# Four tiles of x ahead of Wv, their values made in four banks part by part

## The diff under test

Tiles 1 to 3 are requested without a wait, and Wv when tile 2 has landed; tiles 4 and 5 wait for parts 2 and 3 of Wv. `K1` begins with the transposes of tiles 0 to 3, then the four values of these tiles; `first_values` makes them part of Wv by part, with one open bank for each tile. From tile 4 on the order is as before. VectorE's order is now the list `XORDER`, and `rstd` stands at other places in ScalarE's order. The number of matmuls, transposes, copies and bytes is unchanged.

```diff
--- before.py
+++ after.py
@@ -115,12 +115,12 @@
 KS["t", 7] = _k + 1
 
 
-K1 = []
-for _n0 in range(16):
+AHEAD = 4
+K1 = [("t", _n0, _y) for _n0 in range(AHEAD) for _y in range(2)]
+K1 += [("v", _n0, 0) for _n0 in range(AHEAD)]
+for _n0 in range(AHEAD, 16):
     K1 += [("t", _n0, 0), ("t", _n0, 1)]
-    if _n0 <= 1:
-        K1.append(("v", _n0, 0))
-    elif _n0 >= 3:
+    if _n0 > AHEAD:
         K1.append(("v", _n0 - 1, 0))
 K1.append(("v", 15, 0))
 I1 = {e: i for i, e in enumerate(K1)}
@@ -136,7 +136,11 @@
     return sum(1 for e in HX[:n] if e[0] == "k")
 
 
-SERIAL = 2
+XORDER = [("s", 0), ("h", 0), ("s", 1), ("s", 2), ("h", 1), ("s", 3), ("h", 2), ("h", 3), ("s", 4), ("h", 4),
+          ("s", 5)]
+for _n0 in range(6, 16):
+    XORDER += [("s", _n0), ("h", _n0 - 1)]
+XORDER.append(("h", 15))
 NXT = 5
 NK1 = len(K1)
 
@@ -417,8 +421,8 @@
                         in_=x_in[0, :, 512 * j:512 * (j + 1)]).then_inc(d_x0[j], 16)
         q.dma_start(out=ident.ap(), in_=id16[:, :]).then_inc(d_id, 16)
         for n in range(1, 16):
-            if n <= 3:
-                q.wait_ge(d_wv[n], 16)
+            if AHEAD <= n <= AHEAD + 1:
+                q.wait_ge(d_wv[n - AHEAD + 2], 16)
             if n >= NXT:
                 q.wait_ge(v_h1t, n - NXT + 1)
             q.dma_start(out=xt[n % NXT].ap(), in_=x_in[n, :, :]).then_inc(d_xt[n % NXT], 16)
@@ -454,7 +458,7 @@
 
         g.memset(eps_sb.ap(), EPS).then_inc(g_const, 1)
         g.memset(ones.ap(), 1.0).then_inc(g_const, 1)
-        g.wait_ge(d_x0[0], 16)
+        g.wait_ge(d_xt[2], 16)
         for c in range(4):
             load_wv(c)
         for m in range(4):
@@ -513,10 +517,27 @@
 
 
     def tensor_program(t):
+        def first_values(i):
+            for part in range(4):
+                t.wait_ge(d_wv[part], 16)
+                for x in range(AHEAD):
+                    if part == 0:
+                        t.wait_ge(a_k1, max(i + x - 7, I1["t", x, 1] + 1))
+                    for c in range(4 * part, 4 * part + 4):
+                        mm = t.matmul(bank((i + x) % 8), h1own.ap()[:, c * 1024 + x * 128:c * 1024 + (x + 1) * 128],
+                                      wvb.ap()[:, c * 512:(c + 1) * 512],
+                                      start=(c == 0), stop=(c == 15), skip_group_check=True)
+                    if part == 3:
+                        mm.then_inc(p_k1, 1)
+
         t.wait_ge(d_id, 16)
         for i, (kind, x, y) in enumerate(K1):
             bk = bank(i % 8)
             bk_hf = ps_hf[:, 1024 * (i % 8):1024 * (i % 8 + 1)]
+            if kind == "v" and x < AHEAD:
+                if x == 0:
+                    first_values(i)
+                continue
             if i >= 8:
                 t.wait_ge(a_k1, i - 7)
             if kind == "t":
@@ -529,8 +550,6 @@
                 t.wait_ge(a_k1, I1["t", x, 1] + 1)
                 src, at = (h1own, x) if x < 8 else (h1oth, x - 8)
                 for c in range(16):
-                    if x == 0 and c % 4 == 0:
-                        t.wait_ge(d_wv[c // 4], 16)
                     mm = t.matmul(bk, src.ap()[:, c * 1024 + at * 128:c * 1024 + (at + 1) * 128],
                                   wvb.ap()[:, c * 512:(c + 1) * 512],
                                   start=(c == 0), stop=(c == 15), skip_group_check=True)
@@ -941,13 +960,11 @@
             v.tensor_scalar(h1t[n % 2].ap(), xt[n % NXT].ap(), b2.ap()[:, 0:1], rs.ap(),
                             ALU.subtract, ALU.mult).then_inc(v_h1t, 1)
 
-        for n in range(16):
-            x_stats(n)
-            if n < SERIAL:
+        for kind, n in XORDER:
+            if kind == "s":
+                x_stats(n)
+            else:
                 h1_rows(n)
-            elif n > SERIAL:
-                h1_rows(n - 1)
-        h1_rows(15)
 
         def mixtures(i):
 
@@ -1427,17 +1444,18 @@
         rstd(a, 0)
         for i, (kind, x, y) in enumerate(K1):
             bk = bank(i % 8)
-            if kind == "t" and y == 0 and SERIAL <= x < 15:
-                a.wait_ge(v_h1t, x)
-                rstd(a, x + 1)
+            if kind == "t" and y == 0 and x != 3 and x < 15:
+                k = x if x == AHEAD else x + 1
+                if k >= 2:
+                    a.wait_ge(v_h1t, k - 1)
+                rstd(a, k)
             a.wait_ge(p_k1, i + 1)
             if kind == "t":
                 dst, at = (h1own, x) if x < 8 else (h1oth, x - 8)
                 a.copy(_ap(dst, y * 8192 + at * 128, [[16384, 128], [1024, 8], [1, 128]]),
                        ps_hf[:, 1024 * (i % 8):1024 * (i % 8 + 1)]).then_inc(a_k1, 1)
-                if y == 1 and x < SERIAL:
-                    if x >= 1:
-                        a.wait_ge(v_h1t, x)
+                if y == 1 and x == AHEAD:
+                    a.wait_ge(v_h1t, x)
                     rstd(a, x + 1)
             else:
                 a.copy(vt.ap()[:, x * 512:(x + 1) * 512], bk).then_inc(a_k1, 1)
```

## What the kernel has to compute

```python
def _L0_attn_ref(x, Wq, Wk, Wv, Wo):       # 16 heads of 128, 4 of keys and values, window 1024, 4 sinks
    q, k, v = x @ Wq.T, x @ Wk.T, x @ Wv.T  # then split into heads
    att = softmax(where(mask, q . k * scale, -inf))
    return (att @ v).reshape(b, t, c) @ Wo.T

def _L0_ffn_ref(h, w_gate_up, w_down):
    gate, up = split(h @ w_gate_up.T)
    return (silu(gate) * up) @ w_down.T

x = L0_attn_x                               # 4 x 2048 x 2048, float32
x = x + layernorm(_L0_attn_ref(layernorm(x), Wq, Wk, Wv, Wo))
x = x + layernorm(_L0_ffn_ref(layernorm(x), w_gate_up, w_down))
```

## Where the time went without the edit

| | us |
|---|---|
| median of 3 runs | 1673.85 (1673.49 to 1674.45) |
| the profiled execution, its own time | 1674.19 |
| its span on the slowest core, core 3 | 1672.6 |
| spans of the 8 cores | 1668.5 to 1672.6 |
| TensorE busy | 1629.6 (97%) |
| VectorE busy | 1073.5 (64%) |
| ScalarE busy | 611.8 (37%) |

### Profiler output for the unedited kernel

How to read it: one execution, slowest core, us unless ns; L and a number is a source line. 1 busy time by engine, 2 the same in 40 slices (tenths; PEclk the granted TensorE clock), 3 DMA queues, 4 the chain that set the end, 5 groups by cost and what they waited for, 6 DMA issues and landing times.

```text
span 1672.6 us, 24625 instructions; the slowest of 8 cores (1668.5 to 1672.6 us)
## 1 busy us (share of the span) xinstructions
PE 1629.6 (97%) x7816; PEld 748.5 (45%) x7816; DVE 1073.5 (64%) x1542; ACT 611.8 (37%) x1009; POOL 123.9 (7%) x238
## 2 busy tenths in 40 slices
PE   3999999999999999999999999999999999999997
PEld 1554444444444444444444444444444444444443
DVE  3976555546764676577567657756755765686657
ACT  1643777756542221221222222122222212222256
POOL 0000100000010001110110101010000101010100
PEclk9999999999999999999999999999999999999999
DMA  8752752123486445544543555355264526536576
GB/s 221 241 98 50 117 100 39 26 51 104 148 178 124 76 76 90 105 85 75 101 84 68 101 101 91 62 101 98 55 110 92 101 51 108 95 57 118 104 207 247
DMA packets 42604, 173.76 MB, mean 104 GB/s; under 512 B 4848, under 2 KB 4976, under 8 KB 37488
## 3 DMA queue, kind: packets, MB, share of 16 engines
q0 software_dynamic: 33408, 121.65, 41.6%
q1 hardware_dynamic: 9072, 50.53, 9.1%
HBM read 277.02 MB, written 16.78 MB: 176 GB/s over the span
## 4 chain that ended last, share of the span: by engine, by line
PE 94%; DVE 2%; DMA 2%; ACT 1%; issue 1%; DVEq 0%; POOL 0%; ACTq 0%; SPq 0%; POOLq 0%
PE ps L773 44%; PE ps L779 20%; PE ps L707 5%; PE ps L696 5%; PE ps L549 4%; PE ps L534 3%; PE ps L900 3%; PE ps L743 2%; PE ps L671 2%; PE ps L642 2%; DMA xt<-x_tiles 1%; PE ps L526 1%; DMA wvb<-wv_pe 1%; PE ps L682 0%; PE ps L718 0%
## 5 line engine op out<-in xcount | busy, mean ns | idle before, releaser
L773 PE MATMUL ps<-h,wpair 128*128 128x512 f16 x976 | 220.6, 379 | 0.0
L773 PE MATMUL ps<-f,wpair 128*128 128x512 f16 x976 | 220.6, 379 | 0.0
L773 PE MATMUL ps<-h,wrow 128*128 128x512 f16 x976 | 220.6, 379 | 0.0
L1621 ACT COPY ps<-ps 128x512 f32<-128x512 f32 x117 | 66.7, 570 | 286.2 <-PE ps L779 223.4
L1187 DVE TENSOR_TENSOR wrow<-wpair 128x2048 bf16<-128x2048 bf16 x61 | 74.7, 1225 | 136.9 <-PE ps L773 136.9
L773 PEld LDWEIGHTS ps<-h,wpair 128*128 128x128 bf16 x976 | 95.5, 98 | 115.1
L773 PEld LDWEIGHTS ps<-h,wrow 128*128 128x128 bf16 x976 | 95.5, 98 | 115.2
L773 PEld LDWEIGHTS ps<-f,wpair 128*128 128x128 bf16 x976 | 95.5, 98 | 115.2
L1318 DVE TENSOR_TENSOR out_tm<-out_tm,ps 128x512 f32<-128x512 f32 x192 | 126.9, 685 | 19.6 <-PE ps L779 18.4
L506 POOL DMA_DIRECT2D wpair<-wgu_pe x128 | 68.4, 544 | 842.1 <-PE ps L779 339.9
L707 PE MATMUL ps<-wob,qyh 128*128 128x512 bf16 x512 | 119.1, 379 | 1.0 <-DVE qyh L1123 1.0
(11 more groups left out here) (189 smaller groups left out, 2178.3 us busy)
## 6 DMA issues: line engine op xcount, KB each, us to landing
wpair<-wgu_pe POOLq DMA_DIRECT2D x128, 512.0 KB, 7.7
wpair<-wd_pe POOLq DMA_DIRECT2D x62, 512.0 KB, 7.1
xt<-x_tiles SPq DMA_DIRECT2D x15, 1024.0 KB, 7.0
wqp<-wq_pe POOLq DMA_DIRECT2D x16, 512.0 KB, 5.9
wob<-wo_t POOLq DMA_DIRECT2D x16, 512.0 KB, 12.0
xo<-x_tiles SPq DMA_DIRECT2D x8, 1024.0 KB, 6.6
x2s<-row SPq DMA_DIRECT2D x8, 1024.0 KB, 8.8
x2r<-x2s SPq DMA_DIRECT2D x8, 1024.0 KB, 16.5
```

The source lines that it names most:

```text
L773: mm = t.matmul(bk, weights[:, c * 128:(c + 1) * 128], moving(c), start=(first and c == 0), stop=(c == 7), skip_group_check=True)
L1621: a.copy(b4, b3).then_inc(a_c, 1)
```

## A guess before measuring

TensorE was taken to bound the first stage from tile 5's transposes on; tile 5 coming 3.5 us earlier, against 1 to 2 us for a cold restart, gave 2 us less: 1671.8 us, range 1668.8 to 1675.0 us.

## Timing with the edit

Change in run time: +0.16%.

The changed kernel takes 1676.41 us (median) where the kernel before takes 1673.80 us on the same chip: ratio 1.0016, 95% interval 1.0009 to 1.0022, so 2.6 us slower. Some executions are slower on one or both dies; the ratios and intervals leave these out and the medians in microseconds do not, which moves a difference by 0.2 us at most. The profiled execution took 1677.43 us, 1.0 us above the median, with a span of 1675.8 us on its slowest core, core 1 (before: 1674.19 us, 0.4 us above the median, and 1672.6 us on core 3).

The account below looks back on a forecast made before the run.

Parts of the forecast that it names:

- The bound: First stage: TensorE runs without a gap from tile 5's transposes, 55.07 to 106.34 us; only tile 5's earlier start counts.
- The loads: Start of first stage: x0 to x3 in by 18 us at 3.0 us each, VectorE done with tile 3 at 24.5 us.
- Wv behind the tiles does not hold up the joined values: Joined values: Wv's parts land at about 22, 25, 29 and 33 us; TensorE starts at about 27 us, hardly waiting.
- rstd(4) behind the value copies: ScalarE, behind the four value copies: rstd(4) comes late, tile 5 transposed 9.6 us after the joined values, at 51.6 us.
- The restart at the low clock: TensorE behind tile 4: idles some 6 us, most likely restarts cold, costing 1 to 2 us.
- Sum to the start of the keys: End of first stage: tile 5 transposed 3.5 us earlier, cold restart costs 1 to 2 us; sum 2 us less.
- The tail: Work behind the first stage: only said to follow TensorE's unchanged work; no term for the last stores.
- a way to a slower kernel: Later loads: joined values end at 46 us, not 42, with cold restart: about 1676 us; chance of slower by over 0.2% 0.10.

## Review

### Why the prediction was wrong

The prediction was 1671.8 us, 2 us faster, with a range of 1668.8 to 1675.0 us; measured were 1676.4 us, 2.6 us slower. Most of its mechanism held. What failed first is its estimate of the loads; the two terms behind it were also put too low, and the landing of x4 and the end of the kernel had no term. "Joined values" below are the values of tiles 0 to 3, the 64 matmuls of `first_values`.

- **The bound.** It said that the change matters only by when tile 5 is transposed, since TensorE runs without a gap from there. That held: the rest of the stage takes 51.3 us before, and 51.3 us plus the slow restart after.
- **The loads (the first step that failed).** It counted x0 to x3 at 3.0 us each, from a stretch at 348 GB/s, and had all four in by 18 us and VectorE done with tile 3 at 24.5 us. Measured: x2 came in at 16.9 us, 13.0 us after its request, the second half of x0 came later than before (its statistics began at 9.5 us instead of 8.1 us), with x1 to x3 already asked for, and tile 3 was normalised at 26.5 us. The joined values began at 28.8 us instead of 27, took 15.1 us, and ended at 44.0 us instead of 42. That is 2 us.
- **Wv behind the tiles does not hold up the joined values.** That held: the 64 matmuls ran without a wait, though the third part of Wv came at 30.0 to 33.1 us by core instead of 29 us. But Wv also pushes x4 back, for which the prediction had no term. Wv's four parts stand between x3 and x4, and VectorE idled 11.4 us for x4. With the new load order alone, in the kernel before, the time rose by 4.5 us; with the old orders of the engines that order is no gain. Asking for x4 one part of Wv earlier, with rstd(4) early too, moved its latest landing by 0.4 us (40.4 instead of 40.8 us); the DMA engines were busy throughout (share 1.02 and 1.00).
- **rstd(4) behind the value copies.** The prediction named it and gave 9.6 us from the end of the joined values to tile 5; measured were 10.0 us. With rstd(4) computed ahead of the copies the kernel was 1.2 us slower than before instead of 2.6 us, and the keys began at 104.1 us instead of 106.9 us on the median core. The last core gained only 1.1 us, as there x4 landed at 40.7 us.
- **The restart at the low clock.** Put at 1 to 2 us, it took 2.4 us: tile 5's transposes and tile 4's values took 6.75 us, where the same work takes 4.35 us at the full clock. With 24 needless matmuls in the idle stretch they ran at full clock, and the kernel was 1.6 us slower than before instead of 2.6 us. The Trainium skill, page "TensorE: Matmul & The Clock Gate", section "What's actually happening", says that the idle array is throttled and that activity releases it; the trace agrees, with a granted clock of 1.00 until 48 us, 0.50 from 50 to 58 us and 1.00 again from 60 us.
- **Sum to the start of the keys.** Tile 5 came 1.05 us earlier, not 3.5 us; less 2.4 us this is 1.35 us later (107.69 against 106.34 us), where the prediction had 2 us earlier.
- **The tail (put at nothing).** From the start of the keys to the end of the span the slowest core took 1568.3 us instead of 1566.4 us, and the excess lies in the last stores (median 3.9 us to landing instead of 2.6 us). This is one execution, 1.0 us above the median of its kernel, so the typical excess is smaller: of the 2.6 us between the medians, 1.35 us at the keys leaves some 1.3 us (an estimate). Before, the cores begin the keys between 101.7 and 106.2 us; after, between 105.2 and 107.6 us. Why they came closer together was not tested.

The prediction also named a way to a slower kernel: later loads, with joined values that end at 46 us, for about 1676 us. It was right in kind, and that the time agrees is luck. They ended at 44.0 us, which is half of that delay, and the restart, the 0.4 us ahead of tile 5 and the tail made up the rest.

The main cause, then: the change moved VectorE's idle time rather than removing it, 17.1 us for x1 before against 11.4 us for x4 and 5.0 us for rstd(4) after. The idle stretch that it leaves TensorE behind the joined values drops its clock, and 1.05 us of gain at tile 5 becomes 1.35 us of loss. Two runs show the parts in their traces: with rstd(4) ahead of the copies the rows of tile 4 no longer waited 5.0 us for it, and with TensorE kept busy tile 5's transposes took 1.06 us instead of 1.86 us. Their times alone don't separate them from the changed kernel, as the intervals overlap (1.0006, 0.9997 to 1.0015, and 1.0009, 1.0000 to 1.0018, against 1.0016, 1.0009 to 1.0022). Two things stay open. The 1.9 us at the tail of the profiled execution is seen, but its cause wasn't tried. And VectorE takes the statistics of tiles 5 and 6, twice 2.7 us, between the rows of tile 4 and those of tile 5; no run took tile 5's statistics during the wait for rstd(4), nor put the early rstd(4) and the busy TensorE together.

### What to carry to other kernels

Where two engines pace each other closely (here VectorE's 4.27 us for each tile and TensorE's 4.35 us), count the idle time of the feeding engine before and after: work that is done ahead of a load only helps if that engine's total idle time shrinks. When transfers are reordered while the DMA engines are full, name the transfer that is pushed back and who waits for it. And where small steps for the next batch (here rstd(4)) share an in-order engine with the copies of a long joined group, put them ahead of the copies, and price the clock's restart if the joined group is followed by an idle stretch.

### What the hardware showed that wasn't expected

- The clock falls with a delay. TensorE idled 3.24 us, transposed tile 4 in 1.05 us at the full clock, and only then fell to 1.2 GHz (granted clock 0.60 from 48 to 50 us). In the run with needless matmuls behind tile 4, the first of them already ran at the low clock (granted 0.50 from 48 to 50 us): weight loads 0.43 us apart until 50.7 us.

TensorE's weight loads (PEld) in that run, core 7:

```profile
49.87 0.15 PEld L559 LDWEIGHTS ps<-wvb,h1own 128*128 128x128 f16 x1 [0.28 <-issue]
50.30 0.15 PEld L559 LDWEIGHTS ps<-wvb,h1own 128*128 128x128 f16 x1 [0.28 <-issue]
50.72 3.39 PEld L559 LDWEIGHTS ps<-wvb,h1own 128*128 128x128 f16 x16 [0.28 <-issue]
```

- The granted clock of the profile doesn't show the slow start of the first stage. In the kernel before it reads 1.00 from 36 to 44 us on core 3, while 16 matmuls there took 5.58 us, against 3.45 us at the full clock. In the changed kernel it agrees with the matmuls from its fall at 48 us on (5.10 us for 16 matmuls from 55.67 us, with 0.50 granted until 58 us). So in the first stage the level is read from their durations too.

- Neighbouring cores that finish together seem to finish later. Over the seven kernels profiled, the time from keys to the end of the span was 1566.2 to 1567.4 us where the two cores of a pair (0 and 1, 2 and 3, and so on) began the keys 0.6 us or more apart (21 pairs, 1566.7 us in the mean). It was 1566.3 to 1568.3 us, 1567.5 us in the mean, where they began within 0.5 us (7 pairs). This is an observation over profiles; no run set the distance between two cores on purpose. The Trainium skill, page "HBM Reference", section "Specifications (TRN2)", states that the two cores of a pair share the bandwidth of one memory domain. That would fit, and the slower landing of the stores on cores 0 and 1 (begun at 107.6 and 107.5 us) agrees with it.
